# A shorter first warm-up of TensorE, and the third load of x ahead of the FFN weights

## Chip, cores and metric

The kernel runs on one core of a Trainium2 chip. The metric is device time in microseconds (us); the time of a kernel is the median of its runs. The profile shows one further execution of the same program.

## What is computed

x is (16, 256, 128): 16 sequences of 256 tokens of width 128, all fp32. It goes through a test-time-training attention (a linear model W, updated by one gradient step per token) and a SwiGLU feed-forward network (FFN) with integer weights, each between a layernorm before and a layernorm after, with residuals:

```python
def attn(x, W0, Wkv, bkv, eta):          # x: b, s, d
    v = einsum('bsd,ed->bse', x, Wkv[d:, :]) + bkv[d:]
    def step(W, inp):
        xt, vt = inp                     # one token of all 16 sequences
        y = xt @ W.T
        gW = (2.0 / (b * d)) * ((y - vt).T @ xt)
        return (W - eta * gW, y)
    ...                                  # scan over the 256 tokens

def ffn(x, w_gate, w_up, w_down):        # weights int32, times 1/127
    return (silu(x @ wg.T) * (x @ wu.T)) @ wd.T

x = x + layernorm(attn(layernorm(x)))
x = x + layernorm(ffn(layernorm(x)))
```

## The kernel before

**Tiling.** A chunk is 8 tokens of all 16 sequences, which makes 128 rows; there are 32 chunks, taken in 16 groups (0 to 15) of two. The recurrence over the 8 tokens of a chunk is replaced by matrix products: the Gram matrix of the normalised rows, masked (M and N), gives a triangular system whose inverse is built in three products; only the short chain over chunks (chain_e, chain_u) updates the weights UT one chunk after another.

**Stages of a group on the engines.** VectorE (DVE) takes the statistics of x (x_stats, L635; x_mean_var, L640; negated_means, L645 and L647), GpSimd (POOL) makes rstd and shift from them (L306, L308, L311), ScalarE (ACT) writes the normalised rows xn (L406). TensorE (PE) transposes them (x_transposed, L947), ACT evicts XT (L417), PE forms the Gram matrix (gram, L953), DVE masks it into N and M (write_n, L662; write_m, L655), PE multiplies them (n_squared, L960), ACT evicts Nsq (L422), GpSimd adds the identity to M (i_plus_nt, L320). Then t_first (PE, L968), first_product (DVE, L669), t_second (PE, L975), evict_q (ACT, L426), t_third (PE, L982), second_product (DVE, L675), k_transposed (PE, L990; it takes xs, which GpSimd writes at L315).

**The order.** There is no scheduler and no planner: each engine has its instructions in an order written out by hand, and executes them in that order. Semaphores carry the dependences. An instruction that waits holds everything behind it on its engine.

**Loads.** SyncE (SP) issues all DMAs of the inputs on one queue. `LOADS` cuts the 32 chunks of x into five loads: chunks 0 and 1, 2 and 3, 4 to 7, 8 to 11, 12 to 31; `load_x(i)` (L246) issues one DMA of 64 KB per chunk. The order of issue is load 0, four small attention parameters (eta, W0, the value half of Wkv, its bias), load 1, the three FFN weights gate_i, up_i and down_i (192 KB each, L256 to L258), then loads 2, 3 and 4. Each load of x has its own semaphore; DVE waits for it in x_stats of the first group of the load, so x_stats(2) waits for load 2. The three FFN weights share one semaphore, and `ffn_weights` on DVE (L616, the cast of the integers to fp32) waits for all three of them, whichever it casts:

```python
def ffn_weights(i):
    dve.wait_ge(ffn_params_loaded, 3 * 16)
```

**The start of DVE's order** is x_stats(0), x_mean_var(0), negated_means(0), the attention parameters (L582 to L597), x_stats(1), x_mean_var(1), copy_ut (L607), negated_means(1), scale_masks (L602, L603), write_n(0), write_m(0), ffn_weights(0), x_stats(2), ffn_weights(1), x_mean_var(2), first_product(0), copy_wvt (L611), negated_means(2), write_n(1), write_m(1), second_product(0).

**The start of PE's order** is `keep_warm(20)` (matmuls of a constant tile, into a part of PSUM that nothing reads, L871), setup(0) (L876, takes the shifted weight rows of L597), x_transposed(0), keep_warm(2), gram(0), setup(1), keep_warm(2), n_squared(0), x_transposed(1), t_first(0), gram(1), t_second(0), ffn_weights(0) (L883), t_third(0), n_squared(1), k_transposed(0), x_transposed(2), t_first(1) and on. One fp32 matmul call stands in the trace as two MATMUL records with two weight loads, so keep_warm(20) makes 40 records. keep_warm(20) waits for the constants that GpSimd sets (`pe.wait_ge(consts, 6)`).

Of the kernel before, what the change touches and what calls it, by code (L numbers as in the profile page):

```python
# [42 lines left out]
def ttt_swiglu_kernel(nc, x, w0, wkv, bkv, eta, w_gate, w_up, w_down, out):  # L43
# [30 lines left out]
    LOADS = [(0, GC), (GC, 2 * GC), (2 * GC, 4 * GC), (4 * GC, 6 * GC), (6 * GC, CHUNKS)]  # L74

    with ExitStack() as ctx:
# [167 lines left out]
        @block.sync  # L244
        def _(sp):
            def load_x(i):  # L246
                for n in range(*LOADS[i]):
                    sp.dma_start(X[:, n, :], x_rows[:, :, n, :]).then_inc(x_loaded[i], 16)

            load_x(0)  # L250
            sp.dma_start(eta_col[:], eta.partition_broadcast(P)).then_inc(attn_params_loaded, 16)
            sp.dma_start(w_rows[0][:], w0).then_inc(attn_params_loaded, 16)
            sp.dma_start(w_rows[1][:], wkv[D:2 * D, :]).then_inc(attn_params_loaded, 16)
            sp.dma_start(b_col[:], bkv[0, D:2 * D].rearrange("(p o) -> p o", o=1)).then_inc(attn_params_loaded, 16)
            load_x(1)
            sp.dma_start(gate_i[:], w_gate.rearrange("(t p) d -> p t d", p=P)).then_inc(ffn_params_loaded, 16)  # L256
            sp.dma_start(up_i[:], w_up.rearrange("(t p) d -> p t d", p=P)).then_inc(ffn_params_loaded, 16)
            sp.dma_start(down_i[:], w_down).then_inc(ffn_params_loaded, 16)  # L258
            for i in range(2, len(LOADS)):
                load_x(i)  # L260

            def store(n):
                sp.wait_ge(out_done, n + 1)
                sp.dma_start(out_rows[:, :, n, :], X[:, n, :]).then_inc(stored, 16)

            with sp.Fori(0, CHUNKS - 2 * GC) as n:
                store(n)
            for n in range(CHUNKS - 2 * GC, CHUNKS):
                store(n)
            sp.wait_ge(stored, 16 * CHUNKS)  # L270
# [595 lines left out]
        def _(pe):  # L866
            mm = nc.tensor.matmul

            def keep_warm(times, bank=ps_down):
                for _ in range(times):  # L870
                    mm(bank[:, 3, :], warm[:], warm[:], start=True, stop=True)  # L871

            def setup(i):
                pe.wait_ge(centered, 1)
                pe.wait_ge(w_shifted, i + 1)
                mm(ps_y[i][:, 0, :], w_rows[i][:], center[:], start=True, stop=True).then_inc(setup_psum, 1)  # L876
# [128 lines left out]
                last.then_inc(xn3_psum, 1)  # L1005

            pe.wait_ge(consts, 6)
            keep_warm(20)
            setup(0)
            x_transposed(0)  # L1010
            keep_warm(2)
# [185 lines left out]
```

## Time and profile before

| | |
|---|---|
| median of 3 runs | 135.58 us (135.4 to 135.6) |
| profiled execution, its own time | 135.75 us |
| span of the profiled execution | 134.0 us |
| PE busy | 126.0 us, 94% |
| PE weight loads | 122.2 us, 91% |
| DVE, ACT, POOL busy | 92.5, 97.5, 87.9 us |
| DMA | 5.14 MB in 10242 packets, 13.3% of the engines' span for the hardware queue |

The span is what the trace covers; the profiled execution took 1.75 us more than it. In the rows further down each time is in us from the start of the span. A row of the timeline names the start, the duration, the engine, the line of the kernel, the operation with its output and inputs, how many instructions are merged into the row (x2), and in brackets how long the engine had been idle and whose result ended that. SPq is the queue of SyncE, which issues the DMAs. Instructions of an engine are pipelined: the next may start before the former's end.

### The profile page before, as it was taken

To read this page: it belongs to the slowest core of one execution; us is meant where nothing else is said; L and a number is where in the kernel's file an instruction comes from. 1 tells how busy PE (TensorE), PEld (TensorE's weight loads), DVE (VectorE), ACT (ScalarE), POOL (GpSimd) and SP (SyncE) were. 2 spreads that over 40 slices of the span, in tenths; PEclk is the share of its full clock that TensorE was granted. 3 is DMA by queue.
4 is the path that set the end of the run, shared out by engine and by line. 5 is a ranking of instruction groups with operands and counts; after the bars stand their busy time and mean duration, and the time that the engine had idled before them with its cause. 6 is when DMAs were issued, how large, how long until landed. Compare 5 with 4: busy or idle time off the path is not lost.

```text
span 134.0 us, 3706 instructions
## 1 busy us (share of the span) xinstructions
PE 126.0 (94%) x1098; PEld 122.2 (91%) x1098; DVE 92.5 (69%) x372; ACT 97.5 (73%) x425; POOL 87.9 (66%) x195
## 2 busy tenths in 40 slices
PE   4998999999999999999999999999999999987970
PEld 4996889999999999999999999999999999866960
DVE  0557675858959595959696878778676585876451
ACT  4025567998979797979797979797977887876440
POOL 6323776796787868777777878696959345584231
PEclk9999999999999999999999999999999999999999
DMA  0373333300000101010101010101010101001111
GB/s 24 79 214 112 102 105 100 98 17 7 0 0 5 39 0 42 5 39 2 39 0 44 0 44 2 39 0 46 0 42 0 44 0 39 20 20 46 39 39 39
DMA packets 10242, 5.14 MB, mean 38 GB/s; under 512 B 880, under 2 KB 10224, under 8 KB 10224
## 3 DMA queue, kind: packets, MB, share of 16 engines
q1 hardware_dynamic: 10224, 4.92, 13.3%
q8 instruction: 9, 0.15, 0.4%
q14 instruction: 9, 0.07, 0.2%
HBM read 2.82 MB, written 2.10 MB: 37 GB/s over the span
## 4 chain that ended last, share of the span: by engine, by line
PE 90%; ACT 3%; DVE 2%; POOL 1%; issue 1%; POOLq 0%
PE ps_down L936 16%; PE ps_ffn L925 7%; PE ps_ffn L923 7%; PE ps_chain L902 6%; PE ps_down L871 6%; PE ps_y L895 6%; PE ps_y L905 5%; PE ps_pq L990 5%; PE ps_tgn L953 5%; PE ps_tgn L960 5%; PE ps_pq L968 4%; PE ps_pq L975 4%; PE ps_ffn L1004 3%; PE ps_pq L982 3%; PE ps_tgn L947 2%
## 5 line engine op out<-in xcount | busy, mean ns | idle before, releaser
L300 POOL TENSOR_TENSOR rstd<-meansq_eps,neg_half 128x2 f32<-128x2 f32 (+1 forms) x51 | 36.1, 707 | 4.0
L936 PE MATMUL ps_down<-downT,h 128*128 128x128 f32 x180 | 24.6, 277 | 0.4 <-DVE X L703 0.3
L936 PEld LDWEIGHTS ps_down<-downT,h 128*128 128x128 f32 x180 | 22.2, 192 | 1.1 <-DVE X L703 0.8
L626 DVE SCALAR_TENSOR_TENSOR h<-ps_ffn,silu 128x256 f32<-128x256 f32 (+1 forms) x48 | 19.4, 405 | 5.2 <-ACT silu L386 5.0
L386 ACT ACTIVATE silu<-ps_ffn 128x256 f32<-128x256 f32 (+1 forms) x48 | 18.1, 379 | 4.6 <-PE ps_ffn L925 2.1
L297 POOL TENSOR_TENSOR meansq_eps<-meansq,eps_col 128x2 f32<-128x2 f32 (+1 forms) x51 | 10.0, 196 | 14.1 <-ACT squares L381 13.8
L923 PE MATMUL ps_ffn<-x3hi,gateT 128*128 128x256 f32 (+1 forms) x48 | 17.2, 359 | 0.7 <-DVE h L626 0.7
L406 ACT ACTIVATE xn<-X,shift,rstd 128x128 f32<-128x128 f32 x32 | 14.1, 494 | 4.4 <-POOL shift L311 4.4
L675 DVE TENSOR_TENSOR TT<-ps_pq,TT 64x128 f32<-64x128 f32 x14 | 4.0, 283 | 17.6 <-PE ps_pq L982 17.6
L381 ACT ACTIVATE squares<-ps_down 128x128 f32<-128x128 f32 x30 | 8.0, 274 | 10.9 <-PE ps_down L936 10.9
L315 POOL TENSOR_SCALAR xs<-xn 128x256 f32<-128x256 f32 x16 | 13.7, 859 | 0.0
L923 PE MATMUL ps_ffn<-x3hi,upT 128*128 128x256 f32 (+1 forms) x48 | 13.5, 281 | 0.0
L925 PE MATMUL ps_ffn<-x3lo,gateT 128*128 128x256 f32 (+1 forms) x48 | 13.5, 281 | 0.0
L925 PE MATMUL ps_ffn<-x3lo,upT 128*128 128x256 f32 (+1 forms) x48 | 13.5, 281 | 0.0
L902 PE MATMUL ps_chain<-E,xn 128*128 128x128 f32 x62 | 13.1, 293 | 0.0
L895 PE MATMUL ps_y<-UT,TT 128*128 128x128 f32 x64 | 13.1, 286 | 0.0
L320 POOL TENSOR_TENSOR TT<-M,ident 128x256 f32<-128x256 f32 x16 | 11.8, 736 | 1.5 <-DVE M L655 1.5
L381 ACT ACTIVATE squares<-X,neg_mean_scaled 128x128 f32<-128x128 f32 x32 | 12.5, 393 | 0.2 <-DVE X L682 0.2
L905 PE MATMUL ps_y<-WvT,XT 128*128 128x128 f32 x64 | 12.3, 274 | 0.0
L308 POOL TENSOR_TENSOR rstd<-var,neg_half 128x2 f32<-128x2 f32 x16 | 11.2, 698 | 1.2
L306 POOL TENSOR_TENSOR var<-mean_var,eps_col 128x2 f32<-128x2 f32 x16 | 3.3, 205 | 12.9 <-DVE mean_var L640 12.9
L635 DVE BATCH_NORM_STATS2 raw_stats<-X 128x6 f32<-128x128 f32 x32 | 7.6, 275 | 4.9 <-DMA X<-L_attn_x_dram 4.8
(152 smaller groups left out, 377.3 us busy)
## 6 DMA issues: line engine op xcount, KB each, us to landing
X<-L_attn_x_dram SPq DMA_DIRECT2D x32, 64.0 KB
out_dram<-X SPq DMA_DIRECT2D x32, 64.0 KB
gate_i<-L_ffn_w_gate_dram SPq DMA_DIRECT2D x1, 192.0 KB, 2.8
up_i<-L_ffn_w_up_dram SPq DMA_DIRECT2D x1, 192.0 KB, 2.9
down_i<-L_ffn_w_down_dram SPq DMA_DIRECT2D x1, 192.0 KB, 3.6
w_rows<-L_attn_W_dram SPq DMA_DIRECT2D x1, 64.0 KB, 2.3
w_rows<-L_attn_Wkv_dram SPq DMA_DIRECT2D x1, 64.0 KB, 2.1
eta_col<-L_attn_eta_dram SPq DMA_DIRECT2D x1, 0.5 KB, 2.4
```

The source lines that it names most:

```text
L300: g.tensor_tensor(rstd[i][:, cols], meansq_eps[i][:, cols], neg_half[:, js], ALU.pow).then_inc(rstd_done[i], 1)
L315: g.tensor_scalar(xs[c][:], xn[c][:], SHIFT, None, ALU.add).then_inc(xs_done, 1)
L381: s.activation(squares[i][ffn_buffer(c)][:, j, :], src, ACT.Square, bias=shift, scale=INV_SQRT_D, accum_out=meansq[i][:, n:n + 1]).then_in ...
L386: s.activation(silu[ffn_buffer(c)][t][:, chunks(j), :], tile_bank(c, t, j)[:, chunks(j), :], ACT.Silu, scale=QSCALE).then_inc(silu_done, 1)
L406: s.activation(xn[c][:, j, :], X[:, n, :], ACT.Identity, bias=shift1[:, n:n + 1], scale=rstd1[:, n:n + 1]).then_inc(xn_done, 1)
L626: v.scalar_tensor_tensor(out=h[ffn_buffer(c)][t][:, chunks(j), :], in0=tile_bank(c, t, j)[:, up, :], scalar=QSCALE * QSCALE, in1=silu[ffn_ ...
L895: mm(ps_y[j][:, 0, :], KT[b][:, j, :], UT[:], start=True, stop=False, skip_group_check=True).then_inc(e_psum, 1)
L902: mm(ps_chain[:, 1, :], xn[b][:, j, :], E[:], start=True, stop=True).then_inc(du_psum, 1)
L905: mm(ps_y[j][:, 0, :], XT[b][:, j, :], WvT[:], start=False, stop=True, skip_group_check=True).then_inc(y_psum, 1)
L923: mm(flat, weights[:, t, :], x3hi[ffn_buffer(c)][:, js, :].rearrange("p c r -> p (c r)"), start=True, stop=False)
L925: last = mm(flat, weights[:, t, :], x3lo[ffn_buffer(c)][:, js, :].rearrange("p c r -> p (c r)"), start=False, stop=True)
L936: last = mm(down_rows(c, j), h[ffn_buffer(c)][t][:, j, :], downT[:, t, :], start=(t == 0), stop=(t == HT - 1))
```

## The change

Two edits. The first stretch of warm-up matmuls is 12 calls in place of 20. And SyncE issues the four DMAs of load 2 of x (chunks 4 to 7) directly behind load 1, ahead of the three FFN weight loads, in place of behind them; loads 3 and 4 keep their place behind all of these. No semaphore, no wait and no other engine's order is changed.

```diff
--- before.py
+++ after.py
@@ -253,10 +253,11 @@
             sp.dma_start(w_rows[1][:], wkv[D:2 * D, :]).then_inc(attn_params_loaded, 16)
             sp.dma_start(b_col[:], bkv[0, D:2 * D].rearrange("(p o) -> p o", o=1)).then_inc(attn_params_loaded, 16)
             load_x(1)
+            load_x(2)
             sp.dma_start(gate_i[:], w_gate.rearrange("(t p) d -> p t d", p=P)).then_inc(ffn_params_loaded, 16)
             sp.dma_start(up_i[:], w_up.rearrange("(t p) d -> p t d", p=P)).then_inc(ffn_params_loaded, 16)
             sp.dma_start(down_i[:], w_down).then_inc(ffn_params_loaded, 16)
-            for i in range(2, len(LOADS)):
+            for i in range(3, len(LOADS)):
                 load_x(i)
 
             def store(n):
@@ -1005,7 +1006,7 @@
                 last.then_inc(xn3_psum, 1)
 
             pe.wait_ge(consts, 6)
-            keep_warm(20)
+            keep_warm(12)
             setup(0)
             x_transposed(0)
             keep_warm(2)
```

## Rows read from the trace of the kernel before

**Rows 1.** The page: span, and shares of the chain that ended last.

```profile
span 134.0 us, 3706 instructions
...
PE 90%; ACT 3%; DVE 2%; POOL 1%; issue 1%; POOLq 0%
```

**Rows 2.** Stretches, TensorE alone: start and end, length, busy (instructions), granted clock, DMA.

```profile
14.00:30.00 16.00, 15.84 (x146) 1.00 0.29 85
```

**Rows 3.** Chain that ended last, in order of time: start us, us, engine and line.

```profile
1.76 7.65 PE ps_down L871 x40
```

**Rows 4.** Timeline of TensorE, 1.7 to 8.2 us: start, us, engine, line.

```profile
1.76 6.64 PE L871 MATMUL ps_down<-warm 128*128 128x128 f32 x31 [1.76 <-POOL warm L280]
```

**Rows 5.** Timeline of TensorE, 8.2 to 9.2 us.

```profile
8.02 1.39 PE L871 MATMUL ps_down<-warm 128*128 128x128 f32 x11
```

**Rows 6.** Timeline, all engines, of the start: SyncE's DMA issues.

```profile
4.28 1.32 SPq L248 DMA_DIRECT2D X<-L_attn_x_dram  x2
...
5.64 0.46 SPq L256 DMA_DIRECT2D gate_i<-L_ffn_w_gate_dram  x1
...
6.67 0.49 SPq L258 DMA_DIRECT2D down_i<-L_ffn_w_down_dram  x1
...
7.20 13.19 SPq L248 DMA_DIRECT2D X<-L_attn_x_dram  x20
```

**Rows 7.** The page: DMA issues, KB each, us from issue to landing.

```profile
gate_i<-L_ffn_w_gate_dram SPq DMA_DIRECT2D x1, 192.0 KB, 2.8
...
down_i<-L_ffn_w_down_dram SPq DMA_DIRECT2D x1, 192.0 KB, 3.6
...
w_rows<-L_attn_Wkv_dram SPq DMA_DIRECT2D x1, 64.0 KB, 2.1
```

**Rows 8.** Timeline to the write of M of group 0: start, us, engine, [idle before <-releaser].

```profile
6.49 0.88 ACT L406 ACTIVATE xn<-X,shift,rstd 128x128 f32<-128x128 f32 x2 [4.20 <-POOL shift L311]
...
7.00 0.48 DVE L597 TENSOR_SCALAR w_rows<-w_rows,w_off 128x128 f32<-128x128 f32 x2
...
7.96 0.49 DVE L635 BATCH_NORM_STATS2 raw_stats<-X 128x6 f32<-128x128 f32 x2 [0.49 <-DMA X<-L_attn_x_dram]
...
9.67 0.29 DVE L607 COPY UT<-ps_y 128x128 f32<-128x128 f32 x1 [0.94 <-PE ps_y L876]
...
11.07 0.42 DVE L662 SCALAR_TENSOR_TENSOR N<-ps_tgn,mask_n 128x256 f32<-128x256 f32 x1 [0.45 <-PE ps_tgn L953]
...
11.42 0.41 DVE L655 SCALAR_TENSOR_TENSOR M<-ps_tgn,mask_m 128x256 f32<-128x256 f32 x1
```

**Rows 9.** Timeline from the first FFN cast to the first product of group 0.

```profile
11.75 0.35 DVE L616 CAST gate_f<-gate_i 128x384 f32<-128x384 int32 x1
...
12.15 0.49 DVE L635 BATCH_NORM_STATS2 raw_stats<-X 128x6 f32<-128x128 f32 x2
...
12.82 0.23 DVE L640 BATCH_NORM_AGGREGATE mean_var<-raw_stats 128x2 f32<-128x6 f32 x2
...
12.99 0.58 PE L968 MATMUL ps_pq<-TT,Nsq 128*96 128x96 f32 x4 [0.20 <-ACT Nsq L422]
...
13.67 0.35 DVE L669 TENSOR_TENSOR TT<-ps_pq,TT 96x192 f32<-96x192 f32 x1 [0.62 <-PE ps_pq L968]
```

**Rows 10.** Timeline, what follows the first product: DVE, TensorE.

```profile
14.08 0.55 PE L975 MATMUL ps_pq<-TT,Nsq 128*96 128x64 f32 x4
...
14.62 0.41 DVE L655 SCALAR_TENSOR_TENSOR M<-ps_ffn,mask_m 128x256 f32<-128x256 f32 x1
```

**Rows 11.** Timeline, GpSimd's rstd of group 2, its xs of group 0, and who takes it.

```profile
13.13 0.20 POOL L306 TENSOR_TENSOR var<-mean_var,eps_col 128x2 f32<-128x2 f32 x1 [0.46 <-DVE mean_var L640]
...
13.41 0.71 POOL L308 TENSOR_TENSOR rstd<-var,neg_half 128x2 f32<-128x2 f32 x1
...
14.67 0.86 POOL L315 TENSOR_SCALAR xs<-xn 128x256 f32<-128x256 f32 x1
...
15.82 0.71 PE L990 MATMUL ps_pq<-TT,xs 128*128 128x128 f32 x4
```

## The prediction

> **What bounds the kernel now.** I read first the page's chain of work that ended last: 90% of the span is PE, so what counts is where PE's work stands in time [rows 1]. Then the stretches of PE: from 14 to 30 us it is busy 15.84 of 16.00 us at a granted clock of 1.00 [rows 2]. The reader should see there that PE is full from about 14 us on: no slack takes up a late start, and an early one is kept as far as the others follow. So the change is worth what it does to the moment at which PE enters that full stretch. Before it the chain in order of time is one piece, the 40 warm-up records from 1.76 us for 7.65 us [rows 3], and behind it a latency chain through DVE, ACT and PE. The timeline of the first 16 us then says what each engine waits for, above all which idle time stands before DVE's instructions [rows 8, 9].
>
> **First edit: 8 warm-up calls fewer.** The 31 records that touch 1.7 to 8.2 us take 6.64 us, 0.214 us each; from 8.02 us on, 11 records take 1.39 us, about 0.11 apart once the last one's own length is taken off [rows 4, 5]. The granted clock column prints 1.00, but the spacing says that the first 6.4 us ran at the lower level (1.2 GHz) and the rest at 2.4 GHz. With 12 calls there are 24 records, all at the lower level: 24 x 0.214 = 5.1 us, ending at 1.76 + 5.1 = 6.9 us in place of about 9.3. What waits behind them is setup(0), whose weight rows are shifted at about 7.24 (half of the two that start at 7.00), and x_transposed(0), whose xn is complete at 6.49 + 0.88 = 7.37 [rows 8]. So PE is free before its next data, and 1.9 us of the 2.4 can be used.
>
> How much of it passes through DVE is in the brackets: copy_ut stood 0.94 us idle for setup(0), write_n(0) 0.45 us for gram(0); between them DVE had its own work, back from x_stats(1), which waits for load 1 of x at 7.96 [rows 8]. So the write of M(0), and the cast of gate_i behind it, come at most 0.94 + 0.45 = 1.39 us earlier: the cast could start at 11.75 - 1.39 = 10.36 [rows 9]. If PE runs keep_warm(2) and gram(0) at the lower level, the 0.45 shrinks by perhaps 0.2; that is covered by what follows.
>
> Alone, this edit would be stopped by load 2. x_stats(2) starts at 12.15. Load 1's second DMA was issued at 4.28 + 0.66 = 4.94 and had landed by 7.96, 3.0 us later [rows 6, 8] (0.66 is 13.19 / 20). Load 2's fourth DMA is issued at 7.20 + 3 x 0.66 = 9.18, and 3.0 us later it is 12.2: x_stats(2) sat on the landing already. From 12.15 DVE needs 0.90 us to the end of mean_var(2) (12.82 + 0.23), so first_product(0) could start at 13.05 in place of 13.67, using up the 0.62 us that it stood idle for t_first [rows 9]. Worth of the first edit alone: 0.62 us faster, not 1.39.
>
> **Second edit: load 2 ahead of the FFN weights.** Everything that is moved counts here: four DMAs, 4 x 0.66 = 2.64 us of issue time on SP. Load 2 starts to issue at 5.64 in place of 7.20; its last DMA at 7.62 lands by 10.6, 1.6 us earlier. The three weights move back by the whole 2.64 us: gate_i from 5.64 to 8.28, down_i from 6.67 to 9.31 [rows 6]. Loads 3 and 4 keep their times, since the same seven DMAs stand ahead of them. down_i took 3.6 us from issue to landing, gate_i 2.8 [rows 7]. I take 3.6 for down_i, the row of the same transfer: it has the other two right ahead of it and DMAs of x on both sides, before and after the change. So the last weight lands at 9.31 + 3.6 = 12.9 us. Bounds: 2.8 gives 12.1; half a microsecond over 3.6, for some contention with one more neighbour, gives 13.4. The full landing was hidden before: 6.67 + 3.6 = 10.3 against a cast at 11.75 [rows 9], 1.5 us of cover. That cover is gone twice over, by the 2.64 us and by the 1.39 us that the cast would be early.
>
> The wait stands in DVE's order ahead of x_stats(2), ffn_weights(1), x_mean_var(2), first_product(0), copy_wvt and all of group 1, and it asks for all three weights. Nothing of that needs the weights except the casts, but all of it is queued behind.
>
> **The sum.** The cast of gate_i starts at 12.9 in place of 11.75: +1.15. From the start of that cast to the end of mean_var(2) DVE needs 13.05 - 11.75 = 1.30 us [rows 9], now without any wait, so first_product(0) starts at 14.2. It stood 0.62 us idle before, for t_first, which now has long been done (even without the warm-up's gain it ends at 12.99 + 0.58 = 13.57). So first_product(0) moves from 13.67 to 14.2: +1.15 - 0.62 = +0.53 us. Behind it hang t_second(0) at 14.08 on PE, and DVE's own unbroken run to the end of M(1) at 14.62 + 0.41 [rows 10]: both shift by 0.53 and with them all of group 1, the first weight transposes and the chain. PE, which was busy with n_squared(0), x_transposed(1), t_first(0) and gram(1) up to the first product, does these early and then stands idle for some 2.4 us instead.
>
> The side path: GpSimd's rstd of group 2 needs mean_var(2), which is 1.15 late, not 0.53. Its add starts at 13.13 + 1.15 = 14.28, the power at 14.56, which ends at 15.27; then comes shift, and xs(0) starts at about 15.45 in place of 14.67 and ends near 16.3. k_transposed(0) wants it at 15.82 + 0.53 = 16.35 [rows 11]. It just fits; I add nothing for it, and up to 0.1 in the range.
>
> From there PE is full and the shift is carried to the end. On the profiled execution: 135.75 + 0.53 = 136.3, span 134.5. The median of the runs lies 0.17 below the profiled execution, so I predict 135.58 + 0.53 = 136.1 us.
>
> **Rivals.**
>
> *The weights land early enough (not slower).* The break-even is a first product at 13.67, a landing at 12.37, 3.06 us after down_i's issue. For it: gate_i took 2.8, and a 64 KB load took 2.1 [rows 7], and down_i's 3.6 may have been made long by load 2's start, when the engines moved most; against it: after the change load 3 starts behind it in just that way. With 2.8 the landing is 12.1, the first product 13.4, the time 135.3, which is within the noise. With 2.1, the nearest row below, it is 11.4, first product 12.7, 0.97 us early, 134.6. Chance 0.16 of about no change and 0.12 of faster.
>
> The Trainium skill has a rule that speaks for this side (DMA: Bandwidth & Descriptors, the fit for the time of one DMA): about 2.0 us plus bytes over 436 GB/s, measured on another issue path. For 192 KB that is an estimated 2.45 us. By it the landing would be 11.8, the first product 13.1 and the time 135.0. This case's trace does not agree: 2.8 and 3.6 us for the same size [rows 7], so its side stays the smaller one.
>
> *The clock of PE (slower by more).* With 20 calls PE worked without a pause from 1.76 until the records moved to the higher level near 8.2 [rows 4, 5]. Now it pauses from 6.9 to 7.24, and again for about 2.4 us ahead of t_second(0). If the higher level comes late or is lost in the long pause, the matmuls up to 14.2 have time enough: that stretch waits for the weights anyway. But whatever is at the lower level from 14.6 on costs half its length, because PE is full there. If it takes 6.4 us to rise again, as at the start, the price is 3.2 us: 136.1 + 3.2 = 139.3; with 2 us it is 1.0, giving 137.1. Against it: the pauses are short beside the stretch of work, and with 1.2 GHz the early work fills more of the time. It decides only if the level is low behind 14.2. Chance 0.12.
>
> *The change does nothing* (setup(0) is bound elsewhere, the loads don't move): the parameters shifted at 7.24 and the queue's order speak against it; 0.02, in with no change.
>
> **Chances and range.** My forecast, slower by 0.3 to 1.0 us (landing between 12.6 and 13.4): 0.58. No change within 0.2%, about what a measurement of this kernel can tell (135.31 to 135.85): 0.18. Faster: 0.12. Slower through the clock: 0.12. Together: faster 0.12, same 0.18, slower 0.70. Of the range's two ends, 135.2 takes in the landing with gate_i's duration, and leaves out most of the faster case; 137.4 takes in 1.0 from the forecast's upper end and the mild form of the clock's loss. What is left out is below 0.2.
>
> **What would show it.** In the profile of the changed kernel: 24 records of warm-up, ending near 6.9; copy_ut without idle time, near 8.7; a new wait in front of the cast of gate_i on DVE, released by the DMA of the FFN weights, of some 2.3 us, ending near 12.9; x_stats(2) straight behind it without any wait; first_product(0) at 14.2 without idle time; t_second(0) on PE at 14.6 with over 2 us of idle time ahead of it; from 14.6 on records about 0.11 us apart. I am wrong if the last weight lands before 12.4, if xs(0) holds k_transposed(0), if PE's records behind 14.6 are 0.21 us apart, or if a shift of first_product(0) is not found again at the end of the span.

## The result, and the profile after

The changed kernel takes 137.97 us (137.42 to 138.59, 4 runs) against 135.59 before (135.40 to 135.68): ratio 1.018, 95% interval 1.012 to 1.024. In a second measurement it was 137.28 against 135.49, ratio 1.0156 (1.0123 to 1.019). (The ratios here and below are those recorded with their intervals; they are near the quotient of the two medians beside them, not equal to it.) It is slower by 1.8 to 2.4 us, where 0.5 was forecast. The profiled execution took 138.50 us, with a span of 136.8.

The page of the changed kernel, the lines that answer to [rows 1], and its line of PE's granted clock:

```profile
span 136.8 us, 3674 instructions
...
PEclk9999559999999999999999999999999999999999
...
PE 75%; SPq 6%; POOL 5%; DVE 5%; DMA 3%; ACT 2%; issue 2%; POOLq 0%; DVEq 0%
```

PE holds 75% of the chain, not 90%: 6% is SyncE's issues, 3% the DMA of down_i. And in two slices of the clock line, from 13.7 to 20.5 us, stands a 5, half speed.

The chain that ended last, in order of time (start us, us, what), where [rows 3] had one piece of warm-up:

```profile
8.78 0.49 SPq L258
9.31 3.55 DMA down_i<-L_ffn_w_down_dram
12.88 0.36 DVE gate_f L617
...
14.06 0.25 DVE TT L670
14.35 0.90 PE ps_pq L976 x4
```

The end is now followed back to the last weight: issued at 9.31, landed 3.55 us later, cast at 12.88. The timeline of the same stretch, which answers to [rows 8 to 11]:

```profile
1.76 5.43 PE L872 MATMUL ps_down<-warm 128*128 128x128 f32 x24 [1.76 <-POOL warm L281]
...
4.28 3.96 SPq L248 DMA_DIRECT2D X<-L_attn_x_dram  x6
...
7.41 0.46 PE L877 MATMUL ps_y<-center,w_rows 128*128 128x128 f32 x2 [0.21 <-DVE w_rows L598]
...
7.62 0.49 DVE L636 BATCH_NORM_STATS2 raw_stats<-X 128x6 f32<-128x128 f32 x2 [0.16 <-DMA X<-L_attn_x_dram]
...
8.31 0.26 DVE L608 COPY UT<-ps_y 128x128 f32<-128x128 f32 x1
...
9.68 0.41 DVE L656 SCALAR_TENSOR_TENSOR M<-ps_tgn,mask_m 128x256 f32<-128x256 f32 x1
...
11.68 0.71 PE L954 MATMUL ps_ffn<-XT 128*128 128x128 f32 x4
12.88 0.36 DVE L617 CAST gate_f<-gate_i 128x384 f32<-128x384 int32 x1 [2.79 <-DMA down_i<-L_ffn_w_down_dram]
13.16 0.48 DVE L636 BATCH_NORM_STATS2 raw_stats<-X 128x6 f32<-128x128 f32 x2
...
13.97 0.32 DVE L670 TENSOR_TENSOR TT<-ps_pq,TT 96x192 f32<-96x192 f32 x1
...
14.35 0.90 PE L976 MATMUL ps_pq<-TT,Nsq 128*96 128x64 f32 x4 [1.96 <-DVE TT L670]
...
15.39 0.86 POOL L316 TENSOR_SCALAR xs<-xn 128x256 f32<-128x256 f32 x1
...
17.04 1.11 PE L991 MATMUL ps_pq<-TT,xs 128*128 128x128 f32 x4
...
21.71 0.48 PE L903 MATMUL ps_chain<-E,xn 128*128 128x128 f32 x2
```

The 24 warm-up records end at 7.2; the write of M(0) is 1.74 us earlier (9.68 for 11.42), more than the 1.39 that the forecast gave as the most, since load 1 let x_stats(1) start at 7.62 and not at 7.96; DVE then stands 2.79 us idle in front of the cast of gate_i and PE 1.96 us in front of t_second(0) (L976). First_product(0) (L670) starts at 13.97, 0.30 us later than before. Up to here the loss is small. But k_transposed(0) (L991) is 1.22 us late (17.04 for 15.82), and its four records take 1.11 us for 0.71. The stretches of PE (start and end, length, busy (instructions), granted clock, DMA share, GB/s):

```profile
9.00:12.00 3.00, 2.75 (x21) 1.00 0.75 221
12.00:13.50 1.50, 0.39 (x4) 1.00 0.40 119
14.00:15.00 1.00, 0.65 (x4) 0.50 0.37 111
15.00:18.00 3.00, 3.00 (x18) 0.50 0.36 105
18.00:20.50 2.50, 2.50 (x14) 0.50 0.35 102
21.00:24.00 3.00, 2.91 (x28) 1.00 0.39 104
```

From 14 to 20.5 us PE is granted 0.50, its lower level (1.2 GHz); in finer stretches the fall lies between 13.8 and 13.9 and the rise between 20.6 and 20.7. From 15 to 18 it is busy for all 3.00 us and starts 18 records in sight, where the same view of the kernel before has 28. What it did before the clock fell: it had been at the higher level and busy 2.75 of 3.00 us from 9 to 12, ended its last record at 12.39, and then did nothing until 14.35: the clock fell in that pause, some 1.4 us after the last record. So the place of the loss is found; that the idle stretch is its cause is not yet.

### The profile page after: what moved, and what is told of

Read it like the earlier page. It is cut to its first block, busy times and chain, and to the rows that moved or that the text cites. A ratio compares the mean times of both kernels' runs of the same rounds, so it can differ in the third digit from the quotient of the medians.

```text
span 136.8 us, 3674 instructions
## 1 busy us (share of the span) xinstructions
PE 126.8 (93%) x1082; PEld 123.0 (90%) x1082; DVE 92.3 (68%) x372; ACT 97.8 (72%) x425; POOL 88.1 (64%) x195
## 4 chain that ended last, share of the span: by engine, by line
PE 75%; SPq 6%; POOL 5%; DVE 5%; DMA 3%; ACT 2%; issue 2%; POOLq 0%; DVEq 0%
PE ps_down L937 15%; PE ps_ffn L924 7%; PE ps_ffn L926 7%; PE ps_chain L903 5%; PE ps_y L896 5%; PE ps_pq L991 5%; PE ps_y L906 4%; PE ps_tgn L954 4%; SPq L248 4%; PE ps_tgn L961 4%; PE ps_pq L976 4%; PE ps_pq L969 3%; DMA down_i<-L_ffn_w_down_dram 3%; PE ps_ffn L1005 3%; PE ps_pq L983 2%
## 5 line engine op out<-in xcount | busy, mean ns | idle before, releaser
L298 POOL TENSOR_TENSOR meansq_eps<-meansq,eps_col 128x2 f32<-128x2 f32 (+1 forms) x51 | 10.0, 196 | 14.0 <-ACT squares L382 13.8
L316 POOL TENSOR_SCALAR xs<-xn 128x256 f32<-128x256 f32 x16 | 13.7, 859 | 0.0
L903 PE MATMUL ps_chain<-E,xn 128*128 128x128 f32 x62 | 13.1, 293 | 0.0
```

Of the source, the lines that this page charges most:

```text
L316: g.tensor_scalar(xs[c][:], xn[c][:], SHIFT, None, ALU.add).then_inc(xs_done, 1)
L903: mm(ps_chain[:, 1, :], xn[b][:, j, :], E[:], start=True, stop=True).then_inc(du_psum, 1)
```

## The experiments

Two theories stood. *The clock*: PE's idle stretch of 2 us, in which DVE waits for the last FFN weight, takes the higher clock away, and that costs about 1.5 to 2.3 us; the late cast by itself costs 0.3 to 0.5. *The loads*: the late weights carry all of it through the engines that feed PE, whatever the clock. Every experiment is a change of the kernel before or of the changed one. Each run also has its mean granted clock, over its whole span. A mean of 0.991 to 1.00 need be no loss of this kind: in the traces that kept their clock, what brings it below 1.00 is a fall in the last two us, when PE has no work left (0.73 and 0.50 in the last two us of the trace of e9_weights_one_stage_later, 1.00 from 21 us to there).

**Each edit alone.** First edit (e1_warm_only):

```diff
-            keep_warm(20)
+            keep_warm(12)
```

> The first edit alone: 12 warm-up calls, the loads in the order of before. Theory (the clock): the changed kernel lost its time because PE stood idle for about 2 us, from 12.3 to 14.35, and the granted clock then fell to half from 13.8 to 20.7 us; the late weights themselves cost only 0.3 us. Here load 2 still lands at about 12.15 and holds x_stats(2), first_product(0) starts near 13.05 and PE's idle time ahead of t_second(0) is about 1 us: if that is short enough for the clock, 135.0 us, 0.6 below before; if the clock falls anyway, 136 to 138. Rival (load order): only the late weights cost time, so this kernel is faster than before and shows nothing of the loss, whatever its idle time. Rival (start): the pause behind the shorter warm-up is what costs the clock, so the same 137 to 138.6 comes here as with both edits.

Measured: 135.40 against 135.40 us, ratio 0.9998 (0.9985 to 1.0011), mean clock 0.992 or more in all 12 runs. PE's pause ahead of t_second(0) is 0.68 us. The rival that the pause behind the shorter warm-up costs the clock has fallen. The forecast gain of 0.62 us is not there either.

Second edit (e2_load_only), with keep_warm(20):

```diff
             load_x(1)
+            load_x(2)
             sp.dma_start(gate_i[:], w_gate.rearrange("(t p) d -> p t d", p=P)).then_inc(ffn_params_loaded, 16)
```

> The second edit alone: load 2 ahead of the weights, 20 warm-up calls. The last weight should land at 12.9 as with both edits and first_product(0) start near 14.0. Theory (the clock): PE is busy to about 14.0 as before, so its idle time ahead of t_second(0) is 0.3 us, the clock stays up, and only the 0.3 us of the late cast is paid: 135.9. Rival (load order): the late weights carry the whole loss through the engines that feed PE: 137.4 to 138.6 as with both edits.

Measured: 135.97 against 135.40, ratio 1.0039 (1.0024 to 1.0054): 0.53 us slower by the ratio, 0.57 by the medians. So the late weights cost about what was forecast for them, and the edits are not additive: 0.0 and 0.5 alone, 1.8 to 2.4 together. What only the pair has is the long pause of PE. With the second edit alone PE's pause ahead of t_second(0) is 0.59 us, with both 1.96:

```profile
14.22 0.55 PE L976 MATMUL ps_pq<-TT,Nsq 128*96 128x64 f32 x4 [0.59 <-DVE TT L670]
...
16.26 0.68 PE L991 MATMUL ps_pq<-TT,xs 128*128 128x128 f32 x4 [0.20 <-POOL xs L316]
```

**The pause filled** (e3_both_fill8, e5_both_fill4: the same with 4 calls). Nothing else of the changed kernel is touched:

```diff
             t_first(0)
             gram(1)
+            keep_warm(8)
```

> Both edits, and 8 warm-up calls more between gram(0)'s successor gram(1) and t_second(0), which fill PE's idle stretch from 12.3 to 14.35 (16 records of 0.11 us, 1.8 us) and touch nothing else. Theory (the clock): the granted clock stays at 1.00, first_product(0) still starts at 13.97, 0.3 later than before: 135.9 us. Rival (data): the 6.8 us at half clock are without effect, since the late xs and xn hold PE there: no change from both edits, 137.4 to 138.6.

Measured: 136.21 against 135.40, ratio 1.0051 (1.0035 to 1.0068). The 16 records of useless work win back over half of the loss; the 0.8 us that are left are near the 0.6 of the second edit alone. The rival, that late data hold PE whatever its clock, has fallen. Timeline of PE, across the stretch that was idle:

```profile
11.76 0.71 PE L954 MATMUL ps_ffn<-XT 128*128 128x128 f32 x4
12.31 1.95 PE L872 MATMUL ps_down<-warm 128*128 128x128 f32 x16
14.29 0.55 PE L976 MATMUL ps_pq<-TT,Nsq 128*96 128x64 f32 x4
```

> Both edits and 4 warm-up calls between gram(1) and t_second(0), 0.9 us of work in the idle stretch of 2.05 us, so that 1.15 us are left. With 8 such calls it was 136.2 and the clock stayed up. Theory (length of the pause): the kernel with the first edit alone had about 1 us of idle time there and kept its clock, so this one keeps it too: 136.2. Rival (every pause counts): part of the loss is back in some executions: 136.5 to 137.5, clock 0.985.

Measured: 136.30 against 135.49, ratio 1.008 (1.0047 to 1.0114), seven runs. Six are 135.99 to 136.79, one is 137.71 with a mean clock of 0.987. In the profiled one PE was idle for 0.94 us and kept its clock. So the theory that a kernel with a pause of this length always keeps its clock is not fully borne out: one run of seven has a low mean, and how long its pause was no trace shows.

**The changed kernel once more** (after_again).

> The changed kernel once more, to have it on the same chip as the three below. What each edit alone cost or brought was 135.40 (first), 135.97 (second), before 135.40. If the two edits were additive, this would be 136.0. Theory (the clock): it is 137.4 to 138.6, and its mean granted clock lies below that of each edit alone (0.975 to 0.985 against 0.99 to 1.00), in every execution. Rival (chance): the loss of the clock happens in some executions only, and about half of these runs are near 136.

Measured: 137.28 us. Five of six runs took 137.04 to 138.57 with a mean clock of 0.975 to 0.986. One took 136.16 at 0.995, and that one is the profiled one, so that the same program can be read with the clock kept:

```profile
14.21 0.55 PE L976 MATMUL ps_pq<-TT,Nsq 128*96 128x64 f32 x4 [1.86 <-DVE TT L670]
...
16.25 0.68 PE L991 MATMUL ps_pq<-TT,xs 128*128 128x128 f32 x4 [0.20 <-POOL xs L316]
```

```profile
14.00:15.00 1.00, 0.79 (x7) 1.00 0.36 109
15.00:18.00 3.00, 2.77 (x24) 1.00 0.36 105
```

The pause was 1.86 us long, nearly that of the other trace, and the clock stayed at 1.00. k_transposed(0) starts at 16.25 in place of 17.04, the first chain_u (L903) at 19.36 in place of 21.71, and the span is 134.4 in place of 136.8. Of those 2.35 us, 0.14 were there at t_second(0) already; the other 2.2 are the half clock. With the clock kept, the pair does just what the second edit does alone: t_second(0) at 14.21 and 14.22, k_transposed(0) at 16.25 and 16.26, the first chain_u at 19.36 and 19.37, 136.16 and 136.14 us. Both expectations miss in part: the loss is not in every run, but in five of six, not in half. Together with the four runs of the first measurement it is nine of ten. What decides in which run it falls is not settled here.

The nine come in two sizes: three took 138.50 to 138.59 us with a mean clock of 0.975, six took 137.04 to 137.72 with 0.983 to 0.986. Over the 136.16 us of the run that kept its clock that is 2.3 to 2.4 us, and 0.9 to 1.6. The trace above is one of the three. No trace of the six was taken; their mean clock is that of the next kernel's trace (0.984), where the half clock lasted half as long.

**The pause without either edit** (e7_before_dve_late, and e8_before_dve_late_fill8 with 8 warm-up calls in the pause), on the kernel before (the tile `spare` is new, and nothing reads it):

```diff
             x_mean_var(2)
+            for i in range(8):
+                v.tensor_copy(spare[:, i, :, :], gate_i[:])
             first_product(0)
```

> The kernel before, with neither edit, and on DVE 8 more casts of gate_i into a spare tile between x_mean_var(2) and first_product(0); nothing reads them. They end at about 13.05 + 8 x 0.27 = 15.2, so first_product(0) starts 1.55 us later than in before (13.67) and PE stands idle for about 1.5 us more, from 14.05 to 15.6. Theory (the clock): what a pause of PE costs does not depend on the edits; with 1.5 us it is near the edge between 1 us (kept) and 2 us (lost). Lost: 135.4 + 1.55 + 1.9 = 138.9; kept: 137.0. Rival (a pause costs its own length, no more): 137.0 here and the same in the next kernel.

> The kernel just above with 8 warm-up calls between gram(1) and t_second(0), 1.8 us of work on PE in the pause. Both have the same delay on DVE, so their difference is what PE's idleness alone costs. Theory (the clock): 137.0 us and no stretch at half clock, up to 1.9 us less than the kernel above if that one loses its clock. Rival: equal within 0.3 us.

Measured: 138.66 and 137.23 us against 135.49, ratios 1.0257 (1.0222 to 1.0292) and 1.0131 (1.0112 to 1.015). All six runs of the first have a mean clock of 0.988 or less, all five of the second 0.993 or more. Same loads, same warm-up, same delay on DVE: the two differ in whether PE works or waits, and that alone is worth 1.4 us. The end of PE's pause in the kernel without the filling calls, and stretches of PE, first without and then with them:

```profile
15.45 0.55 PE L978 MATMUL ps_pq<-TT,Nsq 128*96 128x64 f32 x4 [2.33 <-DVE TT L670]
```

```profile
16.50:19.50 3.00, 3.00 (x17) 0.50 0.35 97
```

```profile
16.50:19.50 3.00, 3.00 (x30) 1.00 0.33 97
```

PE's pause in the first was 2.33 us. The rival (a pause costs its own length, no more) has fallen. Here the clock did not fall in the pause: PE took up its work at 15.45 at 1.00, and the fall lies between 16.2 and 16.4, while PE was busy. The half clock is also shorter in this trace: the mean granted clock of the stretches 12 to 15, 15 to 18 and 18 to 21 us is 1.00, 0.71 and 0.73, which makes (0.29 + 0.27) x 2 x 3 = 3.4 us at half speed; in the changed kernel's it is 0.80, 0.50 and 0.56, or 6.8 us. That fits the smaller price; why it is shorter no run shows. (One run of the six took 140.05 us at 0.975.)

**The wait taken out of the way.** With both edits, the casts behind the first product (e4_casts_behind_product):

```diff
-            ffn_weights(0)
             x_stats(2)
-            ffn_weights(1)
             x_mean_var(2)
             first_product(0)
+            ffn_weights(0)
+            ffn_weights(1)
```

> Both edits, and DVE's two casts of the FFN weights (with their wait for all three) behind first_product(0) in place of ahead of it. Then x_stats(2) can start at 10.7, when load 2 lands, and first_product(0) near 12.2, when t_first has ended; t_second(0) at 12.4. The weights still land at 12.9, so ffn_weights(0) on PE waits to about 13.3, 0.5 us of idle time, and DVE's copy_wvt, negated_means(2) and write_n(1) wait behind the casts. Theory (the clock): no idle stretch of PE over 1 us, the clock stays up, and M(1) ends about 0.8 us earlier than in before: 134.6 to 135.0. Rival (load order): as long as the weights land at 12.9 the kernel is no faster than before: 135.9 or more.

Measured: 134.92 against 135.40, ratio 0.9969 (0.9954 to 0.9984): faster than the kernel before, though the weights land as late as in the changed one. DVE's timeline:

```profile
10.60 0.49 DVE L636 BATCH_NORM_STATS2 raw_stats<-X 128x6 f32<-128x128 f32 x2 [0.43 <-DMA X<-L_attn_x_dram]
...
12.01 0.35 DVE L670 TENSOR_TENSOR TT<-ps_pq,TT 96x192 f32<-96x192 f32 x1 [0.64 <-PE ps_pq L969]
12.67 0.36 DVE L617 CAST gate_f<-gate_i 128x384 f32<-128x384 int32 x1 [0.30 <-DMA down_i<-L_ffn_w_down_dram]
```

x_stats(2) starts at 10.60, first_product(0) at 12.01, and the wait for the last weight has shrunk to 0.30 us. Without DVE's wait for the weights, the earlier load 2 lets x_stats(2) start 1.55 us earlier than in the kernel before.

The same casts with load 2 in its old place (e6_warm_only_casts: e4 without the second edit).

> The first edit and the casts behind first_product(0), with the loads in the order of before. It tells whether the earlier load 2 is worth anything once the casts are out of the way: with both edits and the casts behind, the time was 134.92 and k_transposed(0) began at 14.95 us against 15.82 in before. Here load 2 lands at 11.8 to 12.1, so x_stats(2) starts there, not at 10.6; first_product(0) follows at about 12.6 and the casts behind it wait for nothing. Theory (two walls of the same height): load 2 at 12 us stands where the weights stood at 12.7, so this gives nearly the same, 135.0 to 135.2, k_transposed(0) near 14.9. Rival (the new order is what gives the gain): 135.4, as the first edit alone.

Measured: 136.11 against 135.52, ratio 1.0049 (1.0027 to 1.007), slower than before; the theory of two equal walls fell, and the rival's 135.4 was missed too. One of the twelve runs (137.46, clock 0.987) lost its clock, the others did not. The timeline of GpSimd and of DVE in that kernel:

```profile
13.22 0.75 POOL L306 TENSOR_TENSOR var<-mean_var,eps_col 128x2 f32<-128x2 f32 x1 [1.92 <-DVE mean_var L640]
14.04 0.70 POOL L308 TENSOR_TENSOR rstd<-var,neg_half 128x2 f32<-128x2 f32 x1
```

```profile
12.37 0.49 DVE L635 BATCH_NORM_STATS2 raw_stats<-X 128x6 f32<-128x128 f32 x2 [1.88 <-DMA X<-L_attn_x_dram]
...
13.30 0.35 DVE L616 CAST gate_f<-gate_i 128x384 f32<-128x384 int32 x1
13.56 0.35 DVE L616 CAST up_f<-up_i 128x384 f32<-128x384 int32 x1
```

Load 2 landed at 12.37, and GpSimd's add for group 2 (L306), 0.20 us elsewhere, took 0.75 beside the two casts, which in this order run just when GpSimd takes up group 2. xs(0) was 0.9 us later than with the first edit alone (14.98 for 14.09), 0.4 of it since the add started later (13.22 for 12.84) and 0.55 by the longer add, and PE waited for xs(0), 0.33 us, until 15.99. That the casts stretch the add is read from their overlap only; no run took them apart.

**One semaphore for each weight** (e10_wait_per_weight), with both edits and no order changed; the line that matters of the diff (SyncE's three loads signal the three semaphores in turn):

```diff
-                dve.wait_ge(ffn_params_loaded, 3 * 16)
+                dve.wait_ge(ffn_params_loaded[i], 16)
```

> Both edits, and one semaphore for each FFN weight, so that each cast waits for its own weight only. No order is changed. gate_i lands 3.0 us after its issue at 8.28, that is 11.3, up_i at 8.78 + 3.1 = 11.9. The cast of gate_i starts at 11.3 in place of 12.88, x_stats(2) at 11.6, the cast of up_i at 12.0, first_product(0) at 12.5. PE's pause from 12.3 to 14.35 shrinks to 0.6 us. Theory (the wait for all three weights, in front of x_stats(2), makes the pause, and the pause costs the clock): 135.0 us, in every run, clock 0.99 or more. Rival (the load order itself costs, by what the DMAs do): 136 or more.

Measured: 134.95 against 135.52, ratio 0.9952 (0.9937 to 0.9967), clock 0.995 or more in all six runs:

```profile
11.25 0.36 DVE L617 CAST gate_f<-gate_i 128x384 f32<-128x384 int32 x1 [1.09 <-DMA gate_i<-L_ffn_w_gate_dram]
11.53 0.48 DVE L636 BATCH_NORM_STATS2 raw_stats<-X 128x6 f32<-128x128 f32 x2
12.29 0.36 DVE L617 CAST up_f<-up_i 128x384 f32<-128x384 int32 x1 [0.28 <-DMA up_i<-L_ffn_w_up_dram]
...
12.72 0.32 DVE L670 TENSOR_TENSOR TT<-ps_pq,TT 96x192 f32<-96x192 f32 x1
```

The cast of gate_i starts at 11.25, 1.63 us earlier than in the changed kernel, and PE's pause is 0.63 us. The two edits as they are become a gain of 0.5%, once a cast waits only for its own weight. That is the strongest sign that neither the load order nor the shorter warm-up was at fault, but the wait for all three in front of x_stats(2).

**GpSimd's order** (e12_per_weight_xs_first), on e10:

```diff
-            rstd_of_x(2)
             shift_xn(0)
+            rstd_of_x(2)
```

> The kernel just above, and on GpSimd shift_xn(0) ahead of rstd_of_x(2) in place of behind it. In every kernel that had first_product(0) early or rstd(2) late, k_transposed(0) ended its wait on xs(0) of GpSimd: 16.25 us with both edits where 15.95 was expected, 15.10 with the first edit alone. Theory (GpSimd's order is the next wall): k_transposed(0) comes 0.2 to 0.5 us earlier than in the kernel above and the time is 134.6 to 134.8. Rival: rstd of group 2, now 0.9 us later, holds x_transposed(2) instead, and nothing is gained: within 0.1 of the kernel above.

Measured: 134.65 us, ratio 0.9939 (0.9919 to 0.9958). k_transposed(0) starts at 14.77 for 15.12 of e10, as the theory had it; against e10's 0.9952 the intervals overlap, so the gain in time is likely, not shown.

**The weights one stage later** (e9_weights_one_stage_later), on the changed kernel; the cut of the diff on DVE, PE and ScalarE:

```diff
@@ VectorE
-            ffn_weights(0)
             x_stats(2)
-            ffn_weights(1)
...
             write_m(1)
+            ffn_weights(0)
             second_product(0)
+            ffn_weights(1)
@@ TensorE
             t_second(0)
-            ffn_weights(0)
             t_third(0)
             n_squared(1)
+            ffn_weights(0)
@@ ScalarE
-            ffn_weights(0)
             write_xn(2)
             evict_nsq(1)
+            ffn_weights(0)
```

> Both edits, and the FFN weights' work one stage later on three engines: DVE's first cast behind write_m(1), its second behind second_product(0); PE's ffn_weights(0) behind n_squared(1); ScalarE's eviction behind evict_nsq(1). The landing at 12.8 then holds nobody. first_product(0) at 12.0, t_second(0) near 12.4 in place of 14.08. Theory (the weights' place in the order): PE enters its full stretch earlier than with the casts just behind first_product(0) (134.92): 134.6, k_transposed(0) near 14.5, no pause of PE over 0.7 us and no stretch at half clock. Rival (another wall): xs(0) on GpSimd, which waits behind rstd of group 2 and its negated mean, holds k_transposed(0) all the same: 134.9 to 135.0.

Measured: 134.40 against 135.52 (134.14 to 135.43, nine runs), ratio 0.9933 (0.9911 to 0.9955). It beats both kernels, and all others here by its median; its interval overlaps those of e10 and e12.

```profile
11.64 0.70 PE L954 MATMUL ps_ffn<-XT 128*128 128x128 f32 x4
12.32 0.55 PE L976 MATMUL ps_pq<-TT,Nsq 128*96 128x64 f32 x4
...
14.33 0.61 PE L991 MATMUL ps_pq<-TT,xs 128*128 128x128 f32 x4
...
17.36 0.48 PE L903 MATMUL ps_chain<-E,xn 128*128 128x128 f32 x2
```

PE has no pause ahead of t_second(0) (12.32) any more, and the first chain_u starts at 17.36 against 18.96 before.

**Where the first edit's gain went** (b1_before_again, b2_before_again, e13_warm_only_again: two more traces of the kernel before and one more of the first edit alone).

> The kernel before once more, for its trace alone. Theory (early rise): the 20 calls end at 8.2 to 8.9 us, not 9.25, first_product(0) starts at 12.8 to 13.3 in place of 13.67, with DVE idle ahead of x_stats(2) for load 2's DMA, and the span is 133.5 to 133.7. Rival (the first trace is typical): the calls end at 9.2, first_product(0) at 13.67, no DVE idle time on load 2, span 134.0; then the missing gain of the first edit has another cause.

> The same kernel a second time, since the moment at which the clock rises differs between executions (5.4 to 7.9 us in the traces so far). The same two expectations as for the first; over the three traces of before, span and start of first_product(0) should move together if the theory holds: 0.1 us earlier there, 0.1 us less span.

> The first edit alone once more. Theory (load 2 is the wall in both kernels): first_product(0) follows x_stats(2)'s start by 0.8 to 0.9 us, and x_stats(2) starts when load 2 lands, 11.8 to 12.4 us, in whichever execution; the gain over the kernel before is then 0 to 0.7 us by chance of both. Rival: x_stats(2) is at 11.9 again and the chain of group 0 is 0.7 us earlier than in both new traces of before.

Measured, in one time each: 135.55, 135.44 and 135.28 us. The first new trace of before, timeline of PE (the warm-up calls and setup(0)) and of DVE (x_stats(2) and first_product(0)):

```profile
1.76 7.47 PE L871 MATMUL ps_down<-warm 128*128 128x128 f32 x40 [1.76 <-POOL warm L280]
9.07 0.39 PE L876 MATMUL ps_y<-center,w_rows 128*128 128x128 f32 x2
```

```profile
12.27 0.49 DVE L635 BATCH_NORM_STATS2 raw_stats<-X 128x6 f32<-128x128 f32 x2 [0.35 <-DMA X<-L_attn_x_dram]
...
13.49 0.35 DVE L669 TENSOR_TENSOR TT<-ps_pq,TT 96x192 f32<-96x192 f32 x1 [0.32 <-PE ps_pq L968]
```

Over the three traces of before, first_product(0) starts at 13.67, 13.49 and 13.37 with spans of 134.0, 133.8 and 133.7: they move together, as expected, and in the two new ones DVE does wait for load 2 (0.35 and 0.28 us). The first edit alone has 12.68 and 12.89 with spans of 133.3 and 133.5. So the trace that the forecast rested on was the one of the three whose warm-up calls ended last: DVE's idle time ahead of first_product(0), 0.62 us there, is 0.32 and 0.40 in the other two. But setup(0) follows the calls at 9.07 and 8.94, so they end later than the 8.2 to 8.9 expected, first_product(0) is later than the 12.8 to 13.3, and the difference of 0.2 to 0.7 us in span that these traces still show is not in the medians (0.0, the interval reaching from -0.2 to +0.15 us). x_stats(2) starts, at load 2's landing, at 11.86 and 12.07 in the two traces of the first edit, and at 12.37 in e6 with the same order of loads. A spread of that size could hide the gain; that stays open.

## Why the prediction was wrong, by its steps

**The step that failed** is the one that puts PE's idle stretch at nothing: "does these early and then stands idle for some 2.4 us instead", with no term in the sum, and, under the rival of the clock, "the pauses are short beside the stretch of work", with a chance of 0.12. What the runs showed in its place: the clock fell to 0.50 at 13.8, in that pause of 1.96 us, and stayed there until 20.6, which cost 2.2 us. The mechanism was seen and priced: half speed behind 14.6 costs, because PE is full there; 1.0 us for a stretch of 2, 3.2 for 6.4. The price was too high: 2.2 us for the stretch from 14.35 to 20.6, where half its length is 3.1, and about 1.4 for the 3.4 us of e7 (against e8), where half is 1.7. What was wrong above all is the weight: the pause cost the clock in nine of ten executions, and the forecast gave that a chance of 0.12 and its sum nothing. In the kernel before nothing like this pause exists, PE's idle times from 9 to 19 us are of about 0.2 us (one is in [rows 9]), so its trace could not say that 2 us are harmless, and the forecast took them so. As an unknown without a row it ought to have had the wide bound, which reaches to 139.3. The range stopped at 137.4, 0.6 below the measured median. Two of the four signs that the prediction named against itself came: records 0.21 us apart behind 14.6, and xs(0) holding k_transposed(0).

The Trainium skill (TensorE: Matmul & The Clock Gate, section HAM oscillation) names waits for a DMA between bursts of matmuls as what puts PE back to half speed, the work behind the wait then starting slow. This case's trace agrees: DVE waits for the DMA of down_i, PE stands idle for 1.96 us behind it, and the granted clock is 0.50 from 13.8 us on. One execution with a pause of 1.86 us kept 1.00.

**Right:** the queue's arithmetic. down_i was issued at 9.31 and landed by 12.88 (9.31 and 12.9 forecast); load 2 let x_stats(2) start at 10.60 where nothing else held it (e4; 10.6 forecast); load 3 starts to issue at 9.84, as before (7.20 + 4 x 0.66). The estimate from the Trainium skill's fit (DMA: Bandwidth & Descriptors, section Anatomy of one DMA), 2.45 us for 192 KB, is for DMAs issued by GpSimd; SyncE's took 3.0, 3.1 and 3.6 us after the change, so that rival fell. Right too: the 24 records, at 0.214 us each, ending near 6.9 (7.2 with the last one's own length); copy_ut without idle time.

**Right in the sum, not in its parts:** +0.53 us for the late cast. The second edit alone costs 0.0039 x 135.4 = 0.53; that the two agree to the last digit is luck. First_product(0) was only 0.30 late with both edits, 0.17 with the second alone (13.84), not 0.53: from the cast to the first product DVE needed 1.09 us, not 1.30. In those 1.30 x_stats(2) followed the cast by 0.40 us, in the changed kernel by 0.28 (a short wait for load 2 would do that; the row shows none), and the first product starts 0.08 before mean_var(2) ends, where the sum let it start behind. (Against the two later traces of before, with 13.49 and 13.37, the lateness is 0.35 to 0.60.) The rest came through the side path that "just fits": xs(0) held k_transposed(0), which with the clock kept started 0.43 late (16.25), with 0.20 us of idle time put down to GpSimd. And the 0.62 us of idle time that the sum used up were in part peculiar to one execution.

**The rival that the change is not slower** had 0.28 and fell: the landing took 3.55 us, and it asked for 3.06 or less. The rival that the change does nothing fell with the new issue times.

## What to carry to other kernels

Before an engine is made to wait, ask which engine goes idle behind it and for how long: where that is PE and it is full behind the pause, a pause longer than any in the trace at hand has no price from that trace, and it belongs into the range with the whole cost of half speed. An idle stretch of 2.0 to 2.3 us in front of a full PE cost 1.4 to 2.2 us more than itself here; useless matmuls in it, or better a shorter wait, took that away. And where a shared semaphore waits for several transfers ahead of work that needs none of them, moving another load in front of them costs whatever exceeds their cover. One semaphore for each transfer turned the same two edits from 1.6 to 1.8% slower into 0.5% faster, and the wait behind the unrelated work into 0.3 to 0.7% faster.

## What the runs showed of the hardware

- PE's granted clock fell to 0.50 in or behind a pause of 1.96 us (nine of ten runs of that kernel, by the mean clock) and 2.33 us (six of six), and did not in the seven traces with pauses of 0.59 to 0.94 us ahead of t_second(0), nor behind pauses of up to 1.28 us ahead of setup(0) (the kernel with the weights one stage later). In the kernel with a pause of 0.94 it was lost in one run of seven, in that with 0.64 in one of twelve, by the mean clock. The same program with a pause of 1.86 us kept it once.
- Where it fell differs: 1.4 us into the pause of 1.96 us in one trace; in another 0.8 us after PE had taken up its work again at 1.00, and while it was busy. It stayed at 0.50 for 6.8 us in the first, though PE was busy for all but the first 0.5 of them, and for 3.4 us in the second.
- The moment at which the clock first rises differs between executions. In this start the first 24 records span 5.43 us in one and 4.57 us in another (the changed kernel; the second trace of the first edit alone), with identical work.
- GpSimd's add of 128 x 2 elements, 0.21 us at the median of its 16 places in that kernel, took 0.75 us where it lay beside DVE's casts of 128 x 384. In the kernel with the weights one stage later its add of 128 x 256, 0.73 us at the median, took 1.11 across such a cast, and its power of 128 x 2, 0.69 at the median, took 1.16. No run took the casts away alone.
